# Attention begins with two of four chunks projected, and a block plan is moved out of an expert pass

## The chip, the core and the metric

The kernel runs on one core of a Trainium2 chip. The metric is the device time of one execution in microseconds (us); lower is better. PE is the matrix engine, DVE the vector engine, ACT the scalar engine, POOL the engine that issues the indirect transfers, SP the engine that issues most of the plain ones. The engines run their own instruction streams and meet at semaphores.

## The reference

The input x has 4 batches of 1024 tokens of width 128. Everything is float32.

```
x = x + 0.5 * ffn(layernorm(x))
x = x + attention(layernorm(x))        # causal, one head of width 128
x = x + 0.5 * ffn(layernorm(x))

ffn(x):  sel = sigmoid(x @ expert_sel.T)            # 64 experts
         the 4 largest of each token are its gates
         out = sum over those 4 of gate * relu(x @ keys[e]) @ values[e]
```

## The kernel before

The 4096 tokens are 32 tiles of 128. They are worked on in two halves of 16 tiles (`HT`); a half holds two batches ("rows" of attention, 8 tiles, `BT`, each), and a chunk is 4 tiles (`CH`). Both expert layers are computed by sorting: a *route* (lines 634 to 663 on PE, 1351 to 1420 on DVE) finds for each token its four experts and its four places in a buffer in device memory, POOL scatters the token rows there one column of 128 at a time (`scatter`, line 556), an *expert pass* (`experts`) runs over the sorted rows, and POOL gathers the results back (`gather`, line 573), which DVE adds up (`combine_pair`, line 1684, eight operations for two tiles). A pass handles 32 groups of 4 tiles of sorted rows; for a group PE does four transposes (line 776), four matmuls with the expert's keys (789) and four with its values (800), and DVE copies the keys of the experts concerned (1709). Passes 0 and 1 are the first layer's halves, passes 2 and 3 the second's, and attention for a half (`attend(0)`, `attend(1)`) stands between. Every engine has the whole program written out in one fixed order, and no scheduler moves anything; what decides is the order of the code and the semaphores. The last lines of each engine are this order:

```
route(1); rank_first(); experts(0); experts(1); attend(0); route(2); attend(1); route(3)
experts(2, begin=False); experts(3); the spreads and joins of the last half
```

`experts` has a `begin` part (the transposes of groups 0 and 1 and the first matmuls of group 0), which before stands for pass 2 inside route(3), and a `rest`. `UNROLLED[r]` is the number of groups at the end of pass r that are written out one by one; the groups ahead of them are a loop. Only a written-out group can have other work beside it.

**The block plan.** The last half's results are not gathered token by token but in blocks of 7 rows, and placed by matmuls (`join`, line 875). That needs tables: which blocks each tile has, where they lie, and a 0/gate matrix for each block row ("picks"). `plan_blocks(k)` builds them in 20 steps, k = 0 to 19, on PE and DVE. On DVE, steps 0 to 2 work out the gates of the half that pass 2 belongs to (16 searches of line 1556, then six operations on small tables); step 3 and step 6 are short chains on a 64x16 table; steps 7 and 8 each fill half of a large table (1619), steps 9 to 12 finish it (1624, four operations each), and steps 7 to 14 each copy one chart from PSUM (1639); step 17 writes the places; `pick_tile` is 7 operations of line 1656. On PE, step 0 is 16 small matmuls (828), steps 4 to 11 each make one chart (844, 845; two buffers, so a chart waits for the copy of the one two before it), steps 13 and 14 are the places (853), steps 16 and 17 and then `spread_two(c)` spread tables for two tiles (862), of which ACT copies a part (`gates_out`, 1247). Before, the 20 steps stand one behind each of the last 20 groups of pass 2, and two more spreads behind the first two groups of pass 3. `spread_two(2)` reuses the PSUM of `spread_two(0)`, so it waits for picks 0 and 1, and `spread_two(3)` for picks 2 and 3.

**Attention.** For a half there are four chunks to be normalised, transposed (612), and projected to Q, K and V (904, 905, 907; ACT and DVE take them out at 1176, 1179 and 1784). Then 16 steps j follow, one for each tile: scores (935), largest value on DVE (1816), exponential on ACT (1212), transpose (948, copied by ACT at 1223), weighted sum (958), and the result added on DVE (1869). A row has 8 tiles, so j = 0 to 3 need chunk 0 alone, j = 4 to 7 chunks 0 and 1, and so on. In between stand the statistics of the next route (`spread`: 4 operations of 1287 and six small ones), combines of gathered tiles, and the next route's own first parts. Before, chunks 0, 1 and 2 are projected ahead of j = 0 and chunk 3 at `LAST_AT = 2`.

## Time and profile before

| what | us |
|---|---|
| median of 3 runs (range) | 663.09 (662.53 to 664.18) |
| the profiled execution's own time | 663.98 |
| its span in the trace | 662.3 |
| PE busy in the span | 570.8 (86%) |
| POOL busy | 427.0 (64%) |
| DVE busy | 392.3 (59%) |
| ACT busy | 358.0 (54%) |

A busy share is an average over stages of different kinds: in the four expert passes PE is all but full, and in the routes and attention the engines wait for one another. The span is the trace's time from first to last instruction, and the execution's time is 1.7 us longer.

### The profile page before, as it was taken

To read this page: it belongs to the slowest core of one execution; us is meant where nothing else is said; L and a number is where in the kernel's file an instruction comes from. 1 tells how busy PE (TensorE), PEld (TensorE's weight loads), DVE (VectorE), ACT (ScalarE), POOL (GpSimd) and SP (SyncE) were. 2 spreads that over 40 slices of the span, in tenths; PEclk is the share of its full clock that TensorE was granted. 3 is DMA by queue.
4 is the path that set the end of the run, shared out by engine and by line. 5 is a ranking of instruction groups with operands and counts; after the bars stand their busy time and mean duration, and the time that the engine had idled before them with its cause. 6 is when DMAs were issued, how large, how long until landed. Compare 5 with 4: busy or idle time off the path is not lost.

```text
span 662.3 us, 15662 instructions
## 1 busy us (share of the span) xinstructions
PE 570.8 (86%) x4257; PEld 507.5 (77%) x4258; DVE 392.3 (59%) x1863; ACT 358.0 (54%) x724; POOL 427.0 (64%) x462
## 2 busy tenths in 40 slices
PE   2699859999989998788866679978999999999797
PEld 2598719999979987557653357757998989998796
DVE  7767573249524556647778635677367453665672
ACT  5275406776767766446443435554755556776500
POOL 3065457777437777777766767754777735777772
PEclk9998868999999999799985879987989999999989
DMA  8999967989689885211111111124877647999794
GB/s 324 391 406 349 371 258 245 287 271 297 227 259 285 271 269 188 65 55 52 52 48 36 53 44 53 52 78 151 283 239 232 212 163 239 287 276 269 213 355 165
DMA packets 86713, 138.67 MB, mean 209 GB/s; under 512 B 12288, under 2 KB 48128, under 8 KB 83456
## 3 DMA queue, kind: packets, MB, share of 16 engines
q1 hardware_dynamic: 70320, 98.85, 44.7%
q0 software_dynamic: 15616, 38.04, 17.9%
q10 hardware_dynamic: 720, 1.08, 0.4%
q8 instruction: 28, 0.46, 0.3%
q14 instruction: 29, 0.24, 0.1%
HBM read 65.31 MB, written 72.61 MB: 208 GB/s over the span
## 4 chain that ended last, share of the span: by engine, by line
PE 65%; DVE 11%; DMA 8%; issue 6%; POOL 5%; ACT 5%; SPq 0%; ACTq 0%; DVEq 0%; POOLq 0%
PE bank L789 18%; PE bank L800 16%; PE bank L776 8%; POOL yg L573 4%; PE bank L875 4%; DMA sorted_in<-yg,work 4%; PE bank L935 2%; DVE res L1684 2%; PE bank L958 2%; PE bank L745 2%; DMA xin<-sorted_in 2%; PE bank L624 2%; PE bank L948 1%; DMA sorted_out<-yout 1%; PE bank L904 1%
## 5 line engine op out<-in xcount | busy, mean ns | idle before, releaser
L573 POOL DMA_INDIRECT yg<-sorted_out,pos x192 | 186.1, 969 | 87.1 <-issue 85.9
L556 POOL DMA_INDIRECT sorted_in<-xln,pos x192 | 187.9, 979 | 79.7 <-issue 57.3
L1709 DVE COPY wk<-keys_sb 128x128 f32 x528 | 91.2, 253 | 115.1 <-PE bank L789 95.7
L789 PE MATMUL bank<-sxT,wk 128*128 128x128 f32 x1056 | 143.4, 280 | 5.4 <-ACT sxT L1136 4.2
L800 PE MATMUL bank<-vals_sb,hT 128*128 x1056 | 140.1, 276 | 0.1
L789 PEld LDWEIGHTS bank<-sxT,wk 128*128 128x128 f32 x1056 | 131.2, 195 | 7.9 <-ACT sxT L1136 5.9
L800 PEld LDWEIGHTS bank<-vals_sb,hT 128*128 128x128 f32 x1056 | 129.0, 193 | 0.8 <-issue 0.5
L1150 ACT COPY yout<-bank 128x512 f32<-128x512 f32 x132 | 77.4, 586 | 51.2 <-PE bank L800 36.3
L1136 ACT COPY sxT<-bank 128x512 f32<-128x512 f32 x132 | 77.8, 590 | 39.5 <-PE bank L776 38.0
L1142 ACT ACTIVATE hT<-bank 128x512 f32<-128x512 f32 x132 | 79.0, 599 | 37.0 <-PE bank L789 35.0
L776 PE MATMUL bank<-ident,xin 128*128 128x128 f32 x528 | 82.9, 282 | 7.4 <-DMA xin<-sorted_in 6.2
L1684 DVE SCALAR_TENSOR_TENSOR res<-yg,gate,res (+1 forms) x192 | 53.2, 347 | 34.6 <-DMA yg<-sorted_out,pos 34.6
L776 PEld LDWEIGHTS bank<-ident,xin 128*128 128x128 f32 x528 | 63.6, 145 | 12.2 <-issue 8.6
L542 POOL DMA_INDIRECT sorted_in<-yg,work x32 | 32.2, 1006 | 50.7 <-ACT yg L1127 45.0
L935 PE MATMUL bank<-work 128*128 128x512 f32 (+3 forms) x96 | 36.8, 494 | 7.2 <-DVE xin L1784 4.2
L1223 ACT COPY work<-bank 128x128 f32<-128x128 f32 (+7 forms) x32 | 20.4, 636 | 35.6 <-PE bank L948 35.6
L612 PE MATMUL bank<-ident,xln 128*128 128x128 f32 x96 | 18.4, 327 | 22.3 <-ACT xln L1071 10.2
L958 PE MATMUL bank<-xin,work 128*128 128x128 f32 x288 | 37.2, 275 | 0.0
L958 PEld LDWEIGHTS bank<-xin,work 128*128 128x128 f32 x288 | 34.5, 192 | 0.0
L948 PE MATMUL bank<-ident,work 128*128 128x128 f32 x144 | 21.7, 278 | 12.1 <-ACT work L1212 12.1
L612 PEld LDWEIGHTS bank<-ident,xln 128*128 128x128 f32 x96 | 13.2, 169 | 24.5 <-issue 11.6
L745 PE MATMUL bank<-xln,work 128*112 128x128 f32 x192 | 29.8, 308 | 2.4 <-ACT yg L1127 2.4
(221 smaller groups left out, 764.6 us busy)
## 6 DMA issues: line engine op xcount, KB each, us to landing
xin<-sorted_in SPq DMA_DIRECT2D x132, 256.0 KB
sorted_out<-yout SPq DMA_DIRECT2D x128, 256.0 KB
sorted_in<-work SPq DMA_DIRECT2D x17, 1024.0 KB, 14.4
keys_sb<-in_L_ffn_keys_dram SPq DMA_DIRECT2D x4, 1024.0 KB, 41.9
vals_sb<-in_L_ffn_values_dram SPq DMA_DIRECT2D x4, 1024.0 KB, 41.6
sorted_in<-xln,pos POOLq DMA_INDIRECT x192, 2.2
yg<-sorted_out,pos POOLq DMA_INDIRECT x192
res<-in_L_attn_x_dram SPq DMA_DIRECT2D x8, 256.0 KB, 9.0
```

The source lines that it names most:

```text
L556: nc.gpsimd.indirect_dma_start(out=Xs[h], out_offset=bass.IndirectOffsetOnAxis(ap=pos[:, t, k:k + 1], axis=0), in_=xln[:, t, :], in_offset ...
L573: nc.gpsimd.indirect_dma_start(out=yg[:, m % YR, k, :], out_offset=None, in_=Ys[h], in_offset=bass.IndirectOffsetOnAxis(ap=pos[:, h * HT + ...
L776: last = nc.tensor.transpose(bank01[:, s, q * P:(q + 1) * P], xin[:, u, q, :], ident[:, :])
L789: last = nc.tensor.matmul(bank23[:, s, q * P:(q + 1) * P], wk[:, u, q, :], sxT[:, s, q * P:(q + 1) * P], start=True, stop=True)
L800: last = nc.tensor.matmul(bank45[:, s, q * D:(q + 1) * D], hT[:, s, q * P:(q + 1) * P], vals_sb[:, bass.ds(e, 1), :].rearrange("p o d -> p ...
L935: last = nc.tensor.matmul(score_bank[j % 2][:, c, 0:n], QT[:, row, i * P:(i + 1) * P], KT[:, row, c * 512:c * 512 + n], start=True, stop=n ...
L958: last = nc.tensor.matmul(bank23[:, j % 2, 0:D], PT[:, j % 2, n * P:(n + 1) * P], V[:, row, n, :], start=(n == 0), stop=(n == i))
L1136: nc.scalar.copy(sxT[:, u % 2, :], bank01[:, u % 2, :]).then_inc(sxT_ready, 1)
L1142: nc.scalar.activation(hT[:, (u + 1) % 2, :], bank23[:, (u + 1) % 2, :], ACT.Relu).then_inc(h_ready, 1)
L1150: nc.scalar.copy(yout[:, u % 2, :, :].rearrange("p q d -> p (q d)"), bank45[:, u % 2, :]).then_inc(y_ready, 1)
L1684: ins = nc.vector.scalar_tensor_tensor(tile_of(res, at), row, gate[:, bass.ds(at, 1), k:k + 1].rearrange("p o d -> p (o d)"), tile_of(res, ...
L1709: last = nc.vector.tensor_copy(wk[:, s, q, :], keys_sb[:, bass.ds(e, 1), :].rearrange("p o d -> p (o d)"))
```

## The change

Three things are changed. First, all 20 steps of the block plan, the spreads 2 and 3, and the picks of tiles 1 to 3 stand together, between route(3) and pass 2, with nothing of the pass beside them; pass 2 then has only 4 groups written out, and its `begin` part comes behind the plan. Second, attention projects only chunks 0 and 1 ahead of j = 0; chunk 2 is projected inside j = 1 and chunk 3 inside j = 8, and the waits for Q, K and V are split so that each tile waits for its own chunk. Third, the work on DVE (and the matching part on ACT) that belongs to chunk 3 moves into j = 6: for the first half its last combine and its statistics, for the second half two combines and its statistics. The combines beside the first attention are at j = 7, 11 and 15 (three) where they were at j = 3, 6, 9 and 12, and route(2) and attention of the second half take what is left over.

```diff
-    UNROLLED = [5 * UN, UN, 5 * UN, UN]
+    UNROLLED = [5 * UN, UN, UN, UN]
+    PLAN_STEPS = 20
-    LAST_AT = 2
+    THIRD_AT, LAST_AT = 1, 8
...
@@ PE, route
-                if r == HALVES + 1:
-                    experts(HALVES, rest=False)
@@ PE, experts, step
-                    if r == LAST - 1 and g is not None and g >= NG - UNROLLED[r]:
-                        plan_blocks(g - (NG - UNROLLED[r]))
-                    if r == LAST and g in (0, 1):
-                        pe.wait_ge(picks_ready, BUILT // 2 * (g + 1))
-                        spread_two(BUILT // 2 + g)
@@ PE, attend
-                turn(0)
-                for c in range(1, final):
-                    turn(c)
-                    project(c - 1)
-                project(final - 1)
+                turn(0)
+                turn(1)
+                project(0)
+                project(1)
...
-                    if j in (0, LAST_AT + 2):
-                        upto_c = 2 * BC * pair + (final if j == 0 else 2 * BC)
-                        pe.wait_ge(q_ready, upto_c)
-                        pe.wait_ge(k_ready, upto_c)
-                        pe.wait_ge(v_ready, upto_c)
+                    if j == 0:
+                        pe.wait_ge(q_ready, first_c + 1)
+                        pe.wait_ge(k_ready, first_c + 1)
+                    elif j == CH:
+                        pe.wait_ge(q_ready, first_c + 3)
+                        pe.wait_ge(k_ready, first_c + 2)
...
-                    if j == LAST_AT:
-                        project(final)
...
+                    if j == THIRD_AT:
+                        project(2)
+                    elif j == LAST_AT:
+                        project(3)
                     weigh(j)
-                    if j == LAST_AT - 1:
-                        turn(final)
+                    if j == THIRD_AT - 1:
+                        turn(2)
+                    elif j == LAST_AT - 1:
+                        turn(3)
@@ PE, the order of the program
             route(3)
-            experts(2, begin=False)
+            for k in range(PLAN_STEPS):
+                plan_blocks(k)
+            for c in range(BUILT // 2, BUILT):
+                pe.wait_ge(picks_ready, 2 * (c - BUILT // 2 + 1))
+                spread_two(c)
+            experts(2)
@@ ACT, attend
+                    if j == BT - 2:
+                        spread_of(3)
@@ ACT, the order of the program
-            experts(2, begin=False)
+            for c in range(BUILT):
+                gates_out(c)
+            experts(2)
@@ DVE, attend
+                def last_chunk():
+                    if pair == 0:
+                        dve.wait_ge(combined, HT - LAG)
+                        spread_rows(1, 3 * CH, range(CH - LAG))
+                        for t in range(HT - LAG, HT, 2):
+                            combine_pair(t, t)
+                        dve.wait_ge(combined, HT)
+                        spread(ATT_BASE[0] + 3, 1, 3 * CH, first=CH - LAG)
+                    else:
+                        combine_next(4 * CH)
+                        attend_spread(pair, 3)
...
-                    if j == BT - 4:
+                    if j == BT - 2:
+                        last_chunk()
                         spread_chunk(0)
-                    elif j == BT - 3:
+                    elif j == BT - 1:
                         shifts(ROUTE_BASE[r], 0)
-                    elif j == BT - 1:
                         spread_chunk(1)
...
+                    if j == LAST_AT - 1:
+                        normalise_chunk(pair, 3)
                     if j + 2 < 2 * BT:
                         largest(j + 2)
@@ DVE, the order of the program
-            attend(0, lambda j: combine_next(min(j // 3 * 2, YR)))
+            attend(0, lambda j: combine_next((j - 3) // 4 * 2))
...
-            experts(2, begin=False)
-            experts(3, rest=False)
+            for k in range(PLAN_STEPS):
+                plan_blocks(k)
             for t in range(1, BUILT):
                 pick_tile(t)
-            experts(3, begin=False)
+            experts(2, begin=False)
+            experts(3)
```

The line numbers in the rows of the changed program are its own; they lie up to 11 from those of before. First place: PE, from the end of route(3) on. Before:

```order
L654 MATMUL bank<-runs,ones_b 128x512 x2
L657 MATMUL bank<-past,ones_b 1x128
L661 MATMUL bank<-start_d,tile_rows 128x512 x2
L776 MATMUL bank<-ident,xin 128x128 x8
L789 MATMUL bank<-sxT,wk 128x128 x4
```

and in the changed program:

```order
L658 MATMUL bank<-past,ones_b 1x128
L662 MATMUL bank<-start_d,tile_rows 128x512 x2
L822 MATMUL bank<-ones_b,runs 64x1 x16
L826 MATMUL bank<-restart,upto 64x16
L838 MATMUL bank<-left,mask 64x128
L839 MATMUL bank<-ident,nT 64x128
...
L847 MATMUL bank<-restart,lg 128x2 x16
L856 MATMUL bank<-work,lg 128x256 x8
L775 MATMUL bank<-ident,xin 128x128 x8
L788 MATMUL bank<-sxT,wk 128x128 x4
```

The plan's matmuls (steps 0, 3, 4 to 11, 13 and 14, 16 and 17, and the spreads 2 and 3) now stand ahead of the first transposes of pass 2.

Second place: DVE, the changed program, behind the last operations of route(3) (`pos` are the places of the scatter):

```order
L1358 SCALAR_TENSOR_TENSOR pos<-slot_tile,rank 128x48
...
L1567 MAX_INDEX topi<-top,lg 128x8 x16
...
L1630 TENSOR_TENSOR lg<-iota_j,restart 64x1024
L1650 COPY work<-bank 64x512
...
L1650 COPY work<-bank 64x512 x3
L1659 SCALAR_TENSOR_TENSOR left<-bank,block_keys 128x56
...
L1667 SCALAR_TENSOR_TENSOR work<-bank,left,nT 128x128 x28
L1766 UNCONDITIONAL_BRANCH
L1766 ISA
L1715 TENSOR_LOAD owner
```

Before, the same places (L1347) are followed at once by the loop of pass 2, which copies keys; now the whole plan and all 28 picks stand between them and that loop.

Third place: DVE inside the second half's attention, from the result of j = 6 (L1877) to the next `largest`. Before, only one small operation (L1291) stands between them:

```order
L1869 SCALAR_TENSOR_TENSOR res<-bank,rinv,res 128x128
L1291 TENSOR_TENSOR shift<-mean,rstd 128x4
L1816 TENSOR_REDUCE nmax<-bank 128x1
L1866 RECIPROCAL rinv<-rowsum 128x1
L1869 SCALAR_TENSOR_TENSOR res<-bank,rinv,res 128x128
```

and in the changed program:

```order
L1877 SCALAR_TENSOR_TENSOR res<-bank,rinv,res 128x128
L1695 SCALAR_TENSOR_TENSOR res<-yg,gate,res 128x128 x16
L1298 BN_STATS stats<-res 128x6 x4
...
L1293 SCALAR_TENSOR_TENSOR var<-dev,mdif 128x4
L1298 BN_STATS stats<-res 128x6 x4
...
L1293 SCALAR_TENSOR_TENSOR var<-dev,mdif 128x4
L1302 TENSOR_TENSOR shift<-mean,rstd 128x4
L1342 TENSOR_SCALAR xln<-res,rstd,shift 128x128 x4
L1820 TENSOR_REDUCE nmax<-bank 128x1
L1874 RECIPROCAL rinv<-rowsum 128x1
L1877 SCALAR_TENSOR_TENSOR res<-bank,rinv,res 128x128
```

Two combines, two sets of statistics and the normalising of chunk 3 now stand between the result of j = 6 and the largest value of j = 9, in DVE's order.

## Rows read from the trace of the kernel before

**Rows 1.** Windows from:to, length, busy us of each engine, PE clock, DMA share, GB/s

```profile
340.00:358.00 18.00, 8.55 (x40) 4.85 (x40) 15.89 (x81) 5.64 (x16) 12.58 (x12) 0.60 0.16 45
457.00:484.00 27.00, 26.83 (x242) 26.62 (x241) 14.46 (x96) 20.16 (x36) 20.64 (x21) 1.00 0.85 267
```

**Rows 2.** Timeline of PE, pass 2: start, length, engine, line, operation

```profile
451.07 1.97 PE L776 MATMUL bank<-ident,xin 128*128 128x128 f32 x8
...
461.62 1.06 PE L800 MATMUL bank<-vals_sb,hT 128*128 x8
...
483.85 1.06 PE L800 MATMUL bank<-vals_sb,hT 128*128 x8
...
541.87 2.10 PE L800 MATMUL bank<-vals_sb,hT 128*128 x16
```

**Rows 3.** Groups of PE's instructions, 483 to 560: busy us, mean ns

```profile
L844 PE MATMUL bank<-left,mask 128*64 128x128 bf16 x16 | 5.3, 332 | 0.0
L845 PE MATMUL bank<-ident,nT 128*64 128x128 f32 x16 | 4.8, 299 | 0.0
L862 PE MATMUL bank<-work,lg 64*128 64x256 f32 x16 | 4.5, 402 | 0.0
L853 PE MATMUL bank<-restart,lg 64*128 64x2 f32 x32 | 3.9, 249 | 0.0
```

**Rows 4.** Timeline of DVE, end of route(3) and the plan

```profile
456.45 0.21 DVE L1347 SCALAR_TENSOR_TENSOR pos<-slot_tile,rank 128x48 uint32<-128x48 int32 x1
...
478.41 0.15 DVE L1584 TENSOR_SCALAR restart<-block_keys 128x1 f32<-128x1 f32 x1
...
487.89 0.17 DVE L1604 CAST restart<-restart 64x16 bf16<-64x16 int32 x1
...
538.10 1.90 DVE L1656 SCALAR_TENSOR_TENSOR work<-bank,left,nT 128x128 f32<-128x128 f32 x7 [5.60 <-ACT nT L1247]
```

**Rows 5.** Groups of DVE's instructions, 478 to 547

```profile
L1709 DVE COPY wk<-keys_sb 128x128 f32 x82 | 14.2, 254 | 17.4 <-PE bank L789 15.4 <-issue 1.8
L1656 DVE SCALAR_TENSOR_TENSOR work<-bank,left,nT 128x128 f32<-128x128 f32 x28 | 7.4, 336 | 5.6 <-ACT nT L1247 5.6
L1639 DVE COPY work<-bank 64x512 f32<-64x512 f32 x8 | 5.4, 680 | 2.2 <-PE bank L845 2.1
L1624 DVE SCALAR_TENSOR_TENSOR lg<-iota_j,restart,lg 64x128 f32<-64x128 f32 x16 | 4.5, 337 | 0.0
...
L1619 DVE TENSOR_TENSOR lg<-iota_j,restart 64x1024 f32<-64x1024 f32 x2 | 2.4, 1205 | 0.0
```

**Rows 6.** Timeline of POOL, its start on the scatter for pass 3 and later

```profile
454.62 0.95 POOL L556 DMA_INDIRECT sorted_in<-xln,pos  x1 [11.76 <-DVE pos L1347]
...
550.10 0.97 POOL L573 DMA_INDIRECT yg<-sorted_out,pos  x1 [12.91 <-issue]
...
626.12 0.95 POOL L585 DMA_INDIRECT vals_sb<-sorted_out,restart  x1 [0.95 <-issue]
```

**Rows 7.** Timeline of DVE and PE, attention of the second half

```profile
359.08 2.20 DVE L1684 SCALAR_TENSOR_TENSOR res<-yg,gate,res 128x128 f32<-128x128 f32 x8
...
375.39 0.46 PE L935 MATMUL bank<-work 128*128 128x128 f32 x2 [0.88 <-DVE xin L1784]
...
385.81 2.07 PE L904 MATMUL bank<-nT,wT 128*128 128x512 f32 x2 [0.68 <-ACT nT L1034]
...
392.28 1.32 PE L935 MATMUL bank<-work 128*128 128x512 f32 x4 [0.99 <-DVE xin L1784]
```

**Rows 8.** Timeline of DVE, results of j = 6 and j = 9, statistics between

```profile
408.33 0.35 DVE L1869 SCALAR_TENSOR_TENSOR res<-bank,rinv,res 128x128 f32<-128x128 f32 x1 [1.94 <-PE bank L958]
...
411.10 0.87 DVE L1287 BATCH_NORM_STATS2 stats<-res 128x6 f32<-128x128 f32 x4
...
412.70 0.55 DVE L1816 TENSOR_REDUCE nmax<-bank 128x1 f32<-128x384 f32 x1
...
415.35 0.35 DVE L1869 SCALAR_TENSOR_TENSOR res<-bank,rinv,res 128x128 f32<-128x128 f32 x1 [0.91 <-PE bank L958]
```

More of the change, by code:

```diff
@@ L1153, in step @@
                             act.dma_start(Ys_g[r][g], yout[:, u % 2, :, :]).then_inc(y_stored[u % 2], 16)
-                    if r == LAST - 1 and g is not None and g - (NG - UNROLLED[r]) in (16, 17):
-                        gates_out(g - (NG - UNROLLED[r]) - 16)
-                    if r == LAST and g in (0, 1):
-                        gates_out(BUILT // 2 + g)
                     if r == 1 and g == NG - 2:
@@ L1184, in attend @@
                 rows_of = lambda c: normalise(base + c, c % 2, HT + c * CH)
-                turned_of = lambda c: copy_turned(base + c, c % 2, bank01[:, c % 2, :])
+                turned_of = lambda c: copy_turned(base + c, c % 2, bank01[:, min(c, 1), :])
                 if pair == 0:
-                    for c in range(final):
-                        turned_of(c)
-                        if c:
-                            project_out(c - 1)
+                    turned_of(0)
+                    turned_of(1)
                 else:
                     act.wait_ge(scattered[1], 16 * TOP * HT)
-                    for c in range(final + 2):
-                        if c >= 2:
-                            turned_of(c - 2)
-                        if c >= 3:
-                            project_out(c - 3)
-                        if 1 <= c <= final:
-                            rows_of(c - 1)
-                        if c < final:
-                            spread_of(c)
-                project_out(final - 1)
+                    spread_of(0)
+                    rows_of(0)
+                    spread_of(1)
+                    rows_of(1)
+                    turned_of(0)
+                    turned_of(1)
+                project_out(0)
+                project_out(1)
+                if pair == 1:
+                    spread_of(2)
                 def exps(j):
@@ L1730, in step @@
                         plan_first(g - (NGR[r] - UNROLLED[r]))
-                    if r == LAST - 1 and g is not None and g >= NG - UNROLLED[r]:
-                        plan_blocks(g - (NG - UNROLLED[r]))
                 def pair_after(g):
@@ L1784, in values_out @@
                     nc.vector.tensor_tensor(V[:, c // BC, (c % BC) * CH:(c % BC + 1) * CH, :],
-                                            (place_v[c % 2] if c < final else bank01[:, 1, :]).rearrange("p (q d) -> p q d", d=D),
+                                            place_v[c].rearrange("p (q d) -> p q d", d=D),
                                             bv_r[:, :].unsqueeze(1).to_broadcast([P, CH, D]), ALU.add).then_inc(v_ready, 1)
                 if pair == 0:
-                    normalise_chunk(0, final - 1)
-                    for c in range(final - 1):
-                        values_out(c)
-                    dve.wait_ge(combined, HT - LAG)
-                    spread_rows(final % 2, final * CH, range(CH - LAG))
-                    for t in range(HT - LAG, HT, 2):
-                        combine_pair(t, t)
-                    values_out(final - 1)
-                    dve.wait_ge(combined, HT)
-                    spread(ATT_BASE[0] + final, final % 2, final * CH, first=CH - LAG)
+                    normalise_chunk(0, 2)
                 else:
@@ L1803, in attend @@
                     attend_spread(pair, 2)
[L1804 to L1811 removed]
+                    dve.wait_ge(scattered[1], 16 * TOP * HT)
+                values_out(0)
+                values_out(1)
+                def last_chunk():
[9 more added lines that the diff above has]
+                        attend_spread(pair, 3)
                 def largest(j):
```

70 lines of the change are left out of this document (38 added, 32 removed).

## The prediction

> **What bounds the kernel now.** I read the page first, then the windows by stage, then the timelines of PE, DVE and POOL around the two places that change. The table's 86% for PE is an average of two kinds of stage. In the middle of pass 2 PE is busy for 26.8 of 27 us at full clock, and DVE for 14.5 of the same 27; in a route PE is busy for 8.6 of 18 us at 0.60 of the clock while DVE is busy for 15.9 [rows 1]. So in an expert pass every matmul that is not the pass's own lengthens it, and DVE has room; in a route it is DVE, with its handovers to PE and ACT, that sets the pace. The reader should see the same in the timeline of pass 2: a group takes (483.85 - 461.62) / 10 = 2.22 us while nothing stands beside the pass, and much more in its last 20 groups [rows 2].
>
> Behind pass 2 the end is set by POOL. Its gather of the half starts at 550.10, after 12.91 us of idleness, runs 60 instructions of about 1.25 us, and the block gathers that feed the joins start at 626.12 [rows 6]. Pass 3 runs beside it. So the time after pass 2 is a constant here: what moves the end of pass 2 moves the end of the kernel, and what only shortens pass 3 gives nothing, beyond a fraction of the 0.95 us that POOL is idle at 626.
>
> **The plan: what pass 2 gets back.** From the values of group 12 at 483.85 to those of group 30 at 541.87 are 18 groups in 58.0 us [rows 2]. Without the plan they take 18 x 2.22 = 40.0, less 0.4 since group 30 has no transposes ahead of it. That returns 58.0 - 39.6 = 18.4 us. It is PE work, as it should be with PE full: 8 charts of two matmuls and two transposes (lines 844 and 845, 5.3 + 4.8 us with overlap), 3.9 us of places, two of the four spreads at 1.1 [rows 3], the 16 small ones of step 0, and a little for a clock below full. If the low clock near 485 stays, only 17 us return; I take 18.5. The two spreads in pass 3 (2.3 us) fall there too, but POOL hides them: I take 0.5 for them.
>
> **The plan: what it costs alone.** In the changed program DVE begins the plan when it has written the last places of route(3), which is 456.45 + 0.21 = 456.66 [rows 4]; PE stands still from 451.07 on, where its transposes of pass 2 begin now [rows 2], apart from the plan's own small matmuls. The path from 456.66, with the durations of before:
>
> - Steps 0 to 3 on DVE: 478.41 to 488.06 is 9.65 us [rows 4], less three sets of four key copies that lie between (4 x 14.2 / 82 = 0.69 each [rows 5]): 7.6.
> - The handover to PE and back, and step 6: five dependent small operations, as in step 3. The row for one is 0.17 [rows 4], about 0.2 with its wait, so 1.0, and 0.5 for the handover: an estimate of 1.5.
> - Steps 7 to 12: 2.4 (line 1619) + 4.5 (line 1624) + six chart copies of 0.68 [rows 5]: 11.0. PE makes a chart in 1.2 us beside them, and a step on DVE takes 1.8, so DVE sets this.
> - Steps 13 and 14: two more copies, 1.4, and about 0.8 of waiting for the last chart, since nothing but the copies is left on DVE: 2.2.
> - The places on PE, 3.9 for both [rows 3], of which 0.7 lies beside the last copy: 3.2. The tables from them on DVE: 0.6.
> - The first spread, 1.1 [rows 3], and ACT's copy, an estimated 0.6, then 28 picks in one run, 7.4 [rows 5], then the last spread, 1.1, which waits for picks 2 and 3: 10.2. Spreads 1 and 2 and ACT's other copies lie beside the picks.
>
> That is 36.3 us and ends at 493.0, so pass 2 starts 493.0 - 451.1 = 41.9 later. These are PE durations at full clock. Now PE has only some 17 us of work in more than 40, less than the share at which the clock read 0.60 [rows 1]. At half clock the PE pieces on the path (0.8 + 3.9 + 1.1 + 1.1, 6.9) double: 48.8. I take 47, nearer the low clock because the nearest row, the route, is there. The first steps of the pass keep their price: its first transposes, 8 instructions in 1.97 us, are already slow today [rows 2].
>
> The Trainium skill, TensorE: Matmul & The Clock Gate, What's actually happening, has PE at 1.2 GHz when idle and 2.4 GHz when busy, with nothing between. By that rule in its strict form the whole plan is slow and costs 48.8 instead of 47; the trace's 0.60 is an average that says mostly slow.
>
> What is queued behind the plan: on PE all of pass 2, on ACT its copies, on DVE the key copies (groups 0 and 1 are already staged in attention). SP's loads of the first groups are there anyway, as POOL ended the scatter of that half at 454.62 - 11.76 = 442.9 [rows 6]. POOL's scatter for pass 3 starts behind the places of route(3), at 454.62 as now, beside the plan instead of beside pass 2, and is needed only at its end. Nothing that bounds the kernel uses the 47 us.
>
> **Attention.** Two terms that nearly cancel. The start comes earlier: scores of j = 0 wait today for V of chunk 2 at 375.39, and those of j = 4 for V of chunk 3 at 392.28, with PE's projection from 385.81 exposed [rows 7]. One chunk's transposes, projection and V less stand ahead of j = 0. Such a piece is the 6.5 us from 385.81 to 392.28 at a low clock and about half of that at full; I take 5 us for the first half and, with a combine and a set of statistics less ahead of it too, 6 for the second. For j = 4 it is another 3 to 4.5, since the scores no longer wait for V and half of chunk 2's projection lies beside DVE and ACT: 8 and 10.5 by j = 6.
>
> Then DVE stops. Between the result of j = 6 and the largest value of j = 9 it has now almost nothing; from result 6 to result 9 are 7.0 us [rows 8]. The change puts there, in the second half, two combines (2 x 2.2 [rows 7]), two statistics (411.10 to 412.70, 1.6 each [rows 8]) and the normalising of chunk 3 (1.3, an estimate: five operations of about 0.27, as a combine takes for each of its eight): 8.9 us. In the first half it is one combine less but another at j = 7. ACT has its statistics of chunk 3 at j = 6 in its own order, so it waits too, and PE's transposes of chunk 3 wait for the normalising. Behind that come the statistics of j = 7, ACT's copies of Q and K (1.4, an estimate from the 0.68 that DVE takes for a copy of that width [rows 5]), an exponential and a transpose: result 9 comes about 15.6 us after result 6, not 7.0, a loss of 8.5 in each half. The first half also ends with a combine at j = 15 (2.2) ahead of route(2), and saves one in the middle (0.5). So the first half: -8 + 8.5 + 2.2 - 0.5 = +2; the second: -10.5 + 8.5 = -2. Term: 0, from -5 (DVE's burst half hidden) to +5 (the early start not carried to j = 6). POOL is no help: its scatter for pass 2 has to end before pass 2, and that now has 40 us to spare.
>
> **Sum.** +47 - 18.5 - 0.5 + 0 = +28. Against the profiled span of 662.3 that is 690.3; the profiled execution took 1.7 more than its span, 663.98, and lies 0.9 over the median of the runs. On the median: 663.1 + 28 = 691.
>
> **Rivals.** (1) *PE stays fast in the plan and attention gains 5*: 41.9 - 18.5 - 0.5 - 5 = +18, 681. For it: no row shows the clock of just this mix of small matmuls. Against: the route's 0.60 [rows 1]. Chance 0.13. (2) *DVE's burst at j = 6 is dearer than what starts earlier, by 5 in all, and the plan is slow throughout*: 48.8 - 17 + 5 = +37, 700. Chance 0.17. (3) *The other side: the plan is hidden and the kernel gets faster.* The mechanism would be that pass 2 could not start before some other thing anyway, POOL's scatter of its rows. It would have to end at 493 - 18.4 = 475 or later for the plan to be free; it ended at 442.9 [rows 6], and pass 2 now begins at 451.07 with its rows there. Then only the 18.4 us would count, and attention: 645. It needs the scatter 30 us later, and attention's start cannot push it so. Chance 0.02. (4) *The plan stands mostly beside DVE work that waits anyway, no change*: pass 2 would have to be bound by DVE today, so that more than 18.4 returned; DVE's 14.5 of 27 [rows 1] excludes it. Chance 0.02.
>
> The forecast has 0.66. The range for 8 in 10 takes in the bounds of both unknown terms nearly to their ends: 681 to 700. About 0.3% (2 us) is what a measurement of this kernel can tell from no change: faster 0.02, same 0.02, slower 0.96.
>
> **What would show the steps.** In the new profile: the first key matmuls of pass 2 some 42 to 49 us later than the end of route(3), with PE nearly empty in between and its clock near 0.5 to 0.6; the picks as one run of 28; all of pass 2 at 2.22 us a group; POOL's gather starting 28 us later than 550 and 76 us from it to the block gathers, as now; in each attention the result of j = 3 some 8 us earlier in its stage and a gap of about 15 us between the results of j = 6 and j = 9. The prediction is wrong if the plan alone takes well under 36 us from the last places of route(3), because DVE's small operations are quicker with nothing between, or if POOL's 60 gathers do not set the end behind pass 2.

## The result, and the profile after

| | before | after |
|---|---|---|
| median of the runs, us | 662.82 (662.53 to 664.18) | 690.32 (688.74 to 693.32) |
| profiled execution, us | 663.98 | 688.74 |
| its span, us | 662.3 | 687.0 |
| mean granted clock of PE | 0.935 | 0.903 |

The changed kernel is slower: ratio 1.041, 95% interval 1.038 to 1.044. The forecast was 691, 681 to 700. The profiled execution of after is the fastest of its runs, so the traces differ by 24.7 us and the medians by 27.5; the 2.8 us between them stand in no trace. A few executions of e1 (2 of 12), e3 (2 of 6) and e5 (1 of 8) were over 1.5% above the fastest of their kernel; the ratios below leave them out, the medians hold them.

The 24.7 us can be followed in four readings of the trace. First PE in the changed kernel, from the end of route(3) to group 30 of pass 2 (start, length, engine, line, operation; in brackets the idle time ahead and what ended it):

```profile
447.33 1.03 PE L662 MATMUL bank<-start_d,tile_rows 64*128 64x512 bf16 x2
448.29 2.08 PE L822 MATMUL bank<-ones_b,runs 128*64 128x1 bf16 x16
461.29 0.22 PE L826 MATMUL bank<-restart,upto 64*64 64x16 bf16 x1 [10.92 <-DVE restart L1615]
...
473.88 6.99 PE L847 MATMUL bank<-restart,lg 64*128 64x2 f32 x32
481.56 3.78 PE L856 MATMUL bank<-work,lg 64*128 64x256 f32 x8 [0.70 <-DVE restart L1662]
487.98 2.07 PE L856 MATMUL bank<-work,lg 64*128 64x256 f32 x4 [2.64 <-DVE work L1667]
491.60 2.07 PE L856 MATMUL bank<-work,lg 64*128 64x256 f32 x4 [1.54 <-DVE work L1667]
493.60 1.97 PE L775 MATMUL bank<-ident,xin 128*128 128x128 f32 x8
...
499.35 1.06 PE L799 MATMUL bank<-vals_sb,hT 128*128 x8
...
526.03 1.06 PE L799 MATMUL bank<-vals_sb,hT 128*128 x8
...
565.61 1.65 PE L799 MATMUL bank<-vals_sb,hT 128*128 x12
```

Route(3) ends at 448.29 where it ended at 451.07 [rows 2]. The plan then stands alone for 493.60 - 448.29 = 45.3 us. The places take 6.99 us instead of 3.9, a spread 2.07 instead of 1.1 [rows 3]. From the values of group 12 (526.03) to those of group 30 (565.61) are 39.6 us, where 58.0 were [rows 2]: 18.4 come back.

The same stretch by windows (from:to, length, busy us of each engine, clock of PE, DMA share, GB/s) shows what the clock did:

```profile
448.30:453.90 5.60, 2.07 (x17) 1.98 (x16) 5.30 (x29) 0.00 (x0) 2.72 (x3) 0.50 0.44 133
453.90:461.30 7.40, 0.01 (x1) 0.01 (x1) 6.96 (x47) 0.00 (x0) 5.57 (x7) 0.50 0.34 120
461.30:473.90 12.60, 11.21 (x34) 5.31 (x34) 11.44 (x30) 0.00 (x0) 9.86 (x10) 0.50 0.14 48
473.90:481.00 7.10, 6.97 (x33) 6.88 (x32) 0.78 (x2) 0.00 (x0) 5.27 (x7) 0.50 0.14 49
481.00:493.60 12.60, 7.85 (x17) 4.83 (x17) 8.99 (x40) 1.30 (x6) 9.55 (x11) 0.50 0.15 51
501.00:526.00 25.00, 25.00 (x227) 25.00 (x226) 7.83 (x44) 18.94 (x35) 19.18 (x20) 1.00 0.88 272
538.00:561.00 23.00, 23.00 (x209) 23.00 (x209) 6.46 (x41) 17.17 (x31) 0.00 (x0) 1.00 0.71 228
```

The clock is 0.50 in all of the plan, the lower level of 1.2 GHz, and 1.00 in the two windows taken inside pass 2. The first 5.2 us of the pass still have the lower one, as its start had in before:

```profile
493.60:498.80 5.20, 5.20 (x25) 4.98 (x25) 0.78 (x4) 2.58 (x6) 3.98 (x5) 0.50 0.52 159
```

DVE is busy for 11.44 of 12.60 us while the charts are made and for 0.78 of 7.10 while the places are: the path passes from the one engine to the other.

POOL, the two starts that set the end:

```profile
573.83 0.98 POOL L574 DMA_INDIRECT yg<-sorted_out,pos  x1 [40.10 <-issue]
...
650.22 0.95 POOL L586 DMA_INDIRECT vals_sb<-sorted_out,restart  x1 [1.01 <-issue]
```

The gather starts 23.7 us later than in [rows 6], the block gathers 24.1 later, with the same 76 us between them; the rest of the kernel takes 36.8 instead of 36.2. POOL was idle for 40.10 us ahead of the gather instead of 12.91, so it didn't cause the loss.

Last, DVE in the attention of the second half, the burst behind the result of j = 6:

```profile
392.65 0.35 DVE L1877 SCALAR_TENSOR_TENSOR res<-bank,rinv,res 128x128 f32<-128x128 f32 x1 [2.80 <-PE bank L960]
392.92 4.28 DVE L1695 SCALAR_TENSOR_TENSOR res<-yg,gate,res 128x128 f32<-128x128 f32 x16
...
400.63 1.23 DVE L1342 TENSOR_SCALAR xln<-res,rstd,shift 128x128 f32<-128x128 f32 x4
...
402.18 0.35 DVE L1877 SCALAR_TENSOR_TENSOR res<-bank,rinv,res 128x128 f32<-128x128 f32 x1
...
408.45 0.69 DVE L1792 TENSOR_TENSOR xin<-bank,bv_r 128x512 f32<-128x512 f32 x1 [3.45 <-PE bank L900]
...
411.67 0.35 DVE L1877 SCALAR_TENSOR_TENSOR res<-bank,rinv,res 128x128 f32<-128x128 f32 x1
```

Result 6 comes 15.7 us earlier than in [rows 8] (392.65 against 408.33), and result 9 only 3.7 earlier (411.67 against 415.35): 19.0 us lie between them instead of 7.0.

### The profile page after: what moved, and what is told of

Same layout as the page of the kernel before. It is cut to its first block, busy times and chain, and to the rows that moved or that the text cites. A ratio compares the mean times of both kernels' runs of the same rounds, so it can differ in the third digit from the quotient of the medians.

```text
span 687.0 us, 15762 instructions
## 1 busy us (share of the span) xinstructions
PE 577.5 (84%) x4254; PEld 515.0 (75%) x4258; DVE 393.2 (57%) x1867; ACT 354.8 (52%) x720; POOL 429.3 (62%) x462
## 4 chain that ended last, share of the span: by engine, by line
PE 62%; DVE 14%; DMA 13%; issue 4%; ACT 4%; POOL 2%; SPq 1%; DVEq 0%; ACTq 0%; POOLq 0%
PE bank L788 15%; PE bank L799 14%; PE bank L775 8%; DMA sorted_in<-yg,work 6%; PE bank L869 4%; PE bank L933 4%; DMA sorted_out<-yout 3%; PE bank L960 3%; DVE res L1695 2%; PE bank L950 2%; DMA xin<-sorted_in 2%; PE bank L744 2%; POOL yg L574 2%; PE bank L613 2%; PE bank L625 1%
## 5 line engine op out<-in xcount | busy, mean ns | idle before, releaser
L557 POOL DMA_INDIRECT sorted_in<-xln,pos x192 | 190.0, 989 | 68.1 <-issue 57.9
L1161 ACT COPY yout<-bank 128x512 f32<-128x512 f32 x132 | 77.4, 586 | 53.5 <-PE bank L799 32.8
L543 POOL DMA_INDIRECT sorted_in<-yg,work x32 | 30.8, 962 | 50.1 <-ACT yg L1138 44.7
L1820 DVE TENSOR_REDUCE nmax<-bank 128x1 f32<-128x128 f32 (+7 forms) x32 | 24.0, 754 | 15.5 <-PE bank L936 15.5
## 6 DMA issues: line engine op xcount, KB each, us to landing
vals_sb<-in_L_ffn_values_dram SPq DMA_DIRECT2D x4, 1024.0 KB, 41.9
```

Of the source, the lines that this page charges most:

```text
L557: nc.gpsimd.indirect_dma_start(out=Xs[h], out_offset=bass.IndirectOffsetOnAxis(ap=pos[:, t, k:k + 1], axis=0), in_=xln[:, t, :], in_offset ...
L1161: nc.scalar.copy(yout[:, u % 2, :, :].rearrange("p q d -> p (q d)"), bank45[:, u % 2, :]).then_inc(y_ready, 1)
```

## The experiments

To compare kernels whose first 260 us are the same but vary by some 3 us from run to run, each trace is cut at the same five points. All in us of the profiled execution; the medians are those of the timed runs, the ratios those to the kernel before, timed in the same round (its medians there: 662.9 for e1 to e4, 663.5 for e5 to e8, 663.3 for e9 to e11). A -0.1 means that the first transposes begin within the length of route(3)'s last matmuls.

| kernel | last values of pass 1 | to end of route(3) | to first transposes of pass 2 | to POOL's gather | to block gathers | to the end | median | ratio, 95% interval |
|---|---|---|---|---|---|---|---|---|
| before | 262.2 | 189.0 | -0.1 | 99.0 | 76.0 | 36.2 | 662.8 | |
| after | 262.4 | 185.9 | 45.2 | 80.2 | 76.4 | 36.8 | 690.3 | 1.041, 1.038 to 1.044 |
| e1 attention alone | 261.1 | 188.4 | 3.9 | 99.1 | 76.3 | 35.8 | 667.1 | 1.004, 1.001 to 1.007 |
| e2 plan alone | 260.5 | 190.5 | 45.3 | 79.8 | 76.4 | 35.8 | 692.0 | 1.043, 1.039 to 1.047 |
| e3 plan with fillers | 260.6 | 186.5 | 48.0 | 79.8 | 76.2 | 37.4 | 690.8 | 1.037, 1.033 to 1.042 |
| e4 gates early | 261.1 | 191.0 | 39.3 | 80.0 | 76.6 | 36.7 | 686.2 | 1.033, 1.029 to 1.037 |
| e5 e1, burst split, combines as before | 260.2 | 183.3 | 3.8 | 96.3 | 76.0 | 36.8 | 657.3 | 0.989, 0.986 to 0.993 |
| e6 e1, burst split | 261.5 | 176.0 | 9.1 | 99.1 | 77.0 | 38.3 | 659.5 | 0.995, 0.992 to 0.998 |
| e7 before, step 0 tripled | 259.6 | 188.3 | -0.1 | 104.1 | 77.4 | 36.0 | 668.9 | 1.010, 1.006 to 1.014 |
| e8 after, step 0 tripled | 261.0 | 187.7 | 45.3 | 81.2 | 76.5 | 38.5 | 690.6 | 1.041, 1.036 to 1.045 |
| e9 e1, split and combines mixed | 259.2 | 174.6 | 5.2 | 98.8 | 76.2 | 36.6 | 653.6 | 0.986, 0.983 to 0.988 |
| e10 after, burst split | 262.0 | 175.0 | 45.4 | 79.2 | 76.3 | 36.4 | 675.2 | 1.018, 1.015 to 1.022 |
| e11 before, key copies in halves | 260.1 | 192.2 | -0.1 | 99.6 | 76.4 | 36.4 | 666.4 | 1.004, 1.002 to 1.007 |

**e1, the changed attention alone.** The changed kernel with the plan put back into the last 20 groups of pass 2:

```
-    UNROLLED = [5 * UN, UN, UN, UN]
-    PLAN_STEPS = 20
+    UNROLLED = [5 * UN, UN, 5 * UN, UN]
...
+                    if r == LAST - 1 and g is not None and g >= NG - UNROLLED[r]:
+                        plan_blocks(g - (NG - UNROLLED[r]))
```

> The changed attention (two chunks ahead, chunk 3 inside j = 6 to 8, combines at 7, 11, 15), with the block plan back inside pass 2 as before. Theory A (what the two traces show: route(3) ends 2.8 us earlier in the changed kernel, and all of the rest is the plan): 2.8 us faster than before, about 660, with the gap from the result of j = 6 to that of j = 9 at 16 and 19 us against 7.5 and 7.0 before, and j = 6 reached 9 and 16 us earlier. Rival B (route(3) is earlier in the changed kernel only because nothing of pass 2 begins inside it, so that attention itself gained nothing): 663, no change.

Neither: 0.4% slower than before, although route(3) ends 0.6 us earlier after pass 1 (188.4 against 189.0). PE found the rows of pass 2 missing; and POOL had lost time in the first attention:

```profile
325.58 0.94 POOL L573 DMA_INDIRECT yg<-sorted_out,pos  x1 [4.82 <-DVE res L1699]
339.52 0.94 POOL L573 DMA_INDIRECT yg<-sorted_out,pos  x1 [4.26 <-DVE res L1699]
342.72 0.94 POOL L573 DMA_INDIRECT yg<-sorted_out,pos  x1 [2.25 <-issue]
...
364.92 0.99 POOL L556 DMA_INDIRECT sorted_in<-xln,pos  x1 [0.30 <-issue]
...
448.31 0.96 POOL L556 DMA_INDIRECT sorted_in<-xln,pos  x1 [0.30 <-issue]
452.96 0.96 POOL L556 DMA_INDIRECT sorted_in<-xln,pos  x1 [3.69 <-DVE pos L1362]
```

The gather of the other half fills a ring of eight tiles, which DVE's combines empty. With the combines at j = 7, 11 and 15 POOL stands for 4.82 and 4.26 us at L1699, the combine. The scatter for pass 2 then starts at 364.92 instead of 359.12 and is 64 instructions in a row until 449.3, where it ended at 442.9 before; PE's first transposes follow at 453.42, 4.1 us behind it, after 3.94 us of idleness. So a cause that no step of the prediction had: POOL's ring.

**e2, the plan alone.** The attention of before, the plan moved: the other half of the diff.

```
-    UNROLLED = [5 * UN, UN, 5 * UN, UN]
+    UNROLLED = [5 * UN, UN, UN, UN]
+    PLAN_STEPS = 20
...
+            for k in range(PLAN_STEPS):
+                plan_blocks(k)
```

> The kernel before with the block plan alone moved out of pass 2, attention as before. Theory A (plan costs 45.3 us of PE's wait and gives back 18.9 inside pass 2): +27 us, about 690, pass 2's values of group 0 at about 502 and its groups at 2.22 us. Rival B (attention is the part that costs, by its stop at j = 6, and the plan is worth about +20): about 683. Rival C (the two parts interact, since an earlier attention makes the plan's start earlier but POOL's scatter for pass 3 then runs into it): over 693.

692.0, as theory A had it within 2 us: the move of the plan makes the whole loss, 45.3 us for 19.2 returned.

**e3, the plan with PE kept busy.** In the changed kernel 128x512 matmuls whose result nobody reads: 40 behind step 0, two or three behind the chart steps, nine ahead of each of the last spreads.

```
             for k in range(PLAN_STEPS):
                 plan_blocks(k)
+                if k == 0:
+                    filler(40)
+                elif 5 <= k < 12:
+                    filler(2)
...
             for c in range(BUILT // 2, BUILT):
+                filler(9)
```

> The changed kernel with filler matmuls on PE (bf16, 128x512, into a PSUM bank that nobody reads) wherever PE waits in the plan: 40 behind step 0, two between charts, three ahead of the tables of DVE, nine ahead of each of the last two spreads. Theory A (the plan's matmuls ran at half clock because PE was nearly idle: places 7.0 us instead of 3.9, spreads 2.1 instead of 1.1, and the first groups of pass 2 slow): granted clock near 1.0 in the plan, plan shorter by 5 us and pass 2's start by 1, so about 6 us faster than the changed kernel, 684. Rival B (the clock does not follow small fillers, or the fillers stand in the way of the plan's own matmuls): within 1 us of the changed kernel, or slower, by up to 4.

```profile
452.40:460.00 7.60, 7.46 (x32) 3.16 (x31) 7.22 (x49) 0.00 (x0) 5.77 (x7) 0.94 0.36 122
460.00:473.00 13.00, 12.55 (x39) 5.55 (x41) 10.96 (x31) 0.00 (x0) 10.09 (x10) 0.64 0.13 46
473.00:480.00 7.00, 6.86 (x39) 5.61 (x38) 1.33 (x2) 0.00 (x0) 5.34 (x6) 0.74 0.18 59
480.00:493.00 13.00, 12.67 (x33) 5.42 (x34) 9.06 (x40) 1.30 (x6) 9.96 (x11) 0.58 0.15 50
```

```profile
475.12 5.12 PE L847 MATMUL bank<-restart,lg 64*128 64x2 f32 x32
...
491.97 2.12 PE L856 MATMUL bank<-mask,before 128*128 128x512 bf16 x9
...
494.02 1.13 PE L861 MATMUL bank<-work,lg 64*128 64x256 f32 x4
```

In these windows of e3 the clock is 0.94, then 0.64, 0.74 and 0.58, though PE is busy for 12.55 of 13.00 us. The places, part of them at the full clock, took 5.12 us instead of 6.99, and the last spread 1.13 instead of 2.07. But the plan took 48.0 us, 2.8 more than without fillers: the fillers between the charts stood ahead of charts that DVE waited for, so that the picks ended 1.3 us later in the plan, and the nine ahead of the last spread (2.12 us) kept it from starting behind them. That is rival B; it doesn't settle what the plan would cost at full clock; it shows that busy time alone did not hold the clock here.

**e4, the gates early.** Steps 0 to 2 of the plan on DVE moved to j = 2 to 5 of the second attention.

```
-                    gates(LAST - 1, (0,))
-                elif k == 1:
-                    gates(LAST - 1, (1,))
-                elif k == 2:
-                    gates(LAST - 1, (2, 3))
...
+                if j in (2, 3, 4, 5):
+                    gates(LAST - 1, (j - 2,))
```

> The changed kernel with the gates of the half that pass 2 belongs to (plan steps 0 to 2 on DVE, 6.0 us from 454.2 to 460.2 in the changed trace) worked out at j = 2 to 5 of the second attention. Theory A (the plan alone is one dependent path that begins with DVE, so what leaves it comes off the total, and DVE has room at those steps): plan 6.0 us shorter, attention 1 to 2 us longer, in all 4 to 5 us faster than the changed kernel, 685 to 686. Rival B (PE's charts or ACT's tables end the plan, not DVE's first part): no change, 690. Rival C (attention takes all of it back): no change, but with route(3) ending 6 us later.

686.2. The plan is 5.9 us shorter (39.3), and route(3) ends later by 2.6 to 5.1 us than in the four traces of the changed attention with the same burst (185.9 to 188.4): a part of what DVE does ahead of the plan is paid for in attention. How large a part the runs don't fix: the medians are 4.1 us apart, as theory A had it, the two traces only 2.3.

**e5, burst split and combines as before**, on e1. The last chunk's work spread over j = 3 to 6, and the ring served as in the kernel before, with the pair of tiles 14 and 15 ahead of j = 0 and ten tiles combined by the end of route(2):

```
-                        combine_next(YR)
+                        combine_next(YR + 2)
...
+                if pair == 0:
+                    dve.wait_ge(combined, HT - LAG)
+                    for t in range(HT - LAG, HT, 2):
+                        combine_pair(t, t)
...
+                    elif pair == 1 and j in (BT - 5, BT - 4):
+                        combine_next(3 * CH + 2 * (j - BT + 6))
+                    elif pair == 1 and j == BT - 3:
+                        attend_spread(pair, 3)
...
-                    if j == LAST_AT - 1:
+                    if j == LAST_AT - 2:
                         normalise_chunk(pair, 3)
...
-            attend(0, lambda j: combine_next((j - 3) // 4 * 2))
+            attend(0, lambda j: combine_next(min(j // 3 * 2, YR)))
```

> The changed attention without the plan's move (the plan is back in pass 2). The work of the last chunk is taken apart over j = 3 to 6 (in the second half combines at j = 3 and 4, spread at j = 5), and the other half's combines stand as in the kernel before: the pair of tiles 14 and 15 ahead of j = 0, then j = 3, 6, 9 and 12, ten tiles by the end of route(2). Theory A (the run with the changed attention alone lost its 2.8 us because combines at j = 7, 11 and 15 held POOL's ring of eight tiles, so that the scatter for pass 2 ended some 6 us later): POOL waits for the ring at most 3 us in the first attention instead of 11, the scatter for pass 2 ends before 444, pass 2's first transposes follow route(3)'s last matmul by less than 2 us, and the whole takes 3 to 7 us less than the kernel before (656 to 660). Theory B (the early start is worth nothing by itself; whatever DVE does earlier it does not do later): within 0.3% of the kernel before or above it, 662 to 668.

657.3, 1.1% faster than before, as theory A had it in time and in POOL's waits: one of 2.02 us was left in the first attention. A was wrong in one number: pass 2 followed route(3) by 3.8 us, not by less than 2. 2.7 of the 6 us lie in pass 2 (96.3 against 99.0), which this edit doesn't touch. The scatter for pass 2 started at 361.02, after POOL had waited 6.75 us for the positions of route(2), since the first attention, with the pair and four combines of the other half in it, is longer.

**e6, burst split only**, on e1: the last chunk's work apart as in e5, but its first-half pair of tiles 14 and 15 at j = 3, eight tiles combined by the end of route(2), and the other half's combines at j = 7, 11 and 15 as in e1.

> The changed attention with the plan in pass 2, and only the last chunk's work taken apart (first half: combine at j = 3, spread at j = 5; second half: combines at j = 3 and 4, spread at j = 5; normalising at j = 6); the other half's combines stay at j = 7, 11 and 15. Theory A (POOL's ring is what costs): result 6 to result 9 shortens from 19.0 to about 12 us in the second attention and route(3) ends 2 to 5 us earlier than at 447, but POOL waits for the ring as before, pass 2's loads come when they came, and the time stays at 665 to 668. Theory C (DVE's burst at j = 6 is what costs): 660 to 662, since pass 2 starts with route(3)'s end.

659.5, and both theories had a part of it. From result 6 to result 9 of the second half are 9.8 us instead of 18.5 in e1, and from pass 1 to the end of route(3) 12.4 us less than in e1 (176.0 against 188.4), more than either theory had. Then PE waits:

```profile
436.53 1.03 PE L661 MATMUL bank<-start_d,tile_rows 64*128 64x512 bf16 x2
446.61 1.73 PE L776 MATMUL bank<-ident,xin 128*128 128x128 f32 x7 [9.04 <-issue]
```

Between route(3)'s last matmuls and pass 2's first transposes of e6 are 9.04 us of idleness: the scatter for pass 2 started at 360.45 (e1: 364.92), and that, not route(3), sets the start. So the burst was worth 12 us, of which POOL let some 7 through (192.3 to 185.1 us from pass 1 to pass 2).

**e7 and e8, the plan's 16 small matmuls of step 0 issued three times**, once in pass 2 (on before), once in the plan alone (on after):

```
-                    for t in range(HT):
+                    for t in 3 * list(range(HT)):
```

> The kernel before (plan in the last 20 groups of pass 2), with the plan's 16 matmuls of step 0 issued three times, so 32 matmuls of 128x1 more (the result is the same). In the trace of before the 16 take 2.05 us. Theory A (PE bounds pass 2, each matmul that isn't the pass's own lengthens it): +4.1 us, 667, and POOL's gather starts at 554 instead of 550. Theory B (the last 20 groups wait for DVE's steps, and PE has slack): less than +1.5 us.

> The changed kernel with the same 32 more matmuls in step 0, which now stand between route(3) and pass 2. Theory A (there PE has nothing to do; they run from 450.3 to 454.4, and DVE begins the plan at 453.8 anyway and needs them only at its second small operation): within 1 us of the changed kernel, 689 to 691. Theory B (the plan alone is a chain of PE too): +4 us, 694.

A in both. In pass 2 the 48 take 5.92 us where the 16 took 2.08, and the stretch from the first transposes to POOL's gather grows by 5.1 us (99.0 to 104.1), 1.3 more than the 3.8 of the matmuls themselves. The windows behind them, of before and then of e7, show where the rest may come from:

```profile
486.90:490.30 3.40, 3.40 (x17) 3.40 (x17) 1.46 (x8) 1.19 (x2) 2.70 (x3) 0.50 0.62 203
486.90:493.70 6.80, 6.80 (x37) 6.79 (x37) 1.70 (x9) 2.18 (x4) 5.18 (x6) 0.50 0.30 95
```

The clock is at the lower level for 3.4 us behind the 16 small matmuls and for 6.8 us behind the 48, with PE busy all the time. Standing alone they take the same 5.92 us and cost nothing: 45.3 us to pass 2 as in after, 690.6 against 690.3. The same PE work is paid in full in a stage that PE bounds, and nothing of it shows at the start of pass 2 where PE only waited.

**e9, between e5 and e6**: on e6, the pair of tiles 14 and 15 at j = 2, the other half's combines at j = 4, 8, 11 and 14, and ten tiles combined by the end of route(2).

```
-                        combine_next(YR)
+                        combine_next(YR + 2)
...
-            attend(0, lambda j: combine_next((j - 3) // 4 * 2))
+            attend(0, lambda j: combine_next(2 * sum(j >= at for at in (4, 8, 11, 14))))
```

> The changed attention with the plan in pass 2, the last chunk's work taken apart (in the first half the pair of tiles 14 and 15 at j = 2, spread at j = 5; in the second half combines at j = 3 and 4, spread at j = 5), and the other half's combines at j = 4, 8, 11 and 14, ten tiles by the end of route(2). It stands between the two last versions: of them one had POOL's ring served and a first attention 8 us longer, the other a short first attention and POOL held by 3.58 + 2.26 us. Both found pass 2 waiting for its rows (3.8 and 9.0 us). Theory A (what binds is when POOL's scatter for pass 2 ends, and that needs both the ring and the first attention short): the scatter ends 2 to 4 us earlier than at 443, total 653 to 657. Theory B (the two gains exclude each other: each combine put early lengthens the first attention by its 2.2 us): like the version with the old combine places, 656 to 660.

653.6, A: 1.4% faster than before and the fastest of all. The scatter for pass 2 starts at 352.33 and ends at 434.9. In its POOL timeline what is left of the ring's waits:

```profile
332.38 0.95 POOL L573 DMA_INDIRECT yg<-sorted_out,pos  x1 [1.83 <-issue]
337.55 0.94 POOL L573 DMA_INDIRECT yg<-sorted_out,pos  x1 [0.30 <-DVE res L1699]
...
352.33 1.08 POOL L556 DMA_INDIRECT sorted_in<-xln,pos  x1 [0.30 <-issue]
```

PE still waits 5.21 us for rows at the start of pass 2, so a next gain could lie in POOL's transfers ahead of it; no run tried that.

**e10, the changed kernel with the burst split**, the same edit as e6:

> The changed kernel (plan alone) with only the last chunk's work taken apart: first half combine at j = 3, spread at j = 5; second half combines at j = 3 and 4, spread at j = 5; normalising at j = 6. With the plan in pass 2 this edit let route(3) end some 9 us earlier than in the changed attention as it is, of which all was lost waiting for the rows of pass 2. Theory A (standing alone, the plan hides POOL's scatter, so that the end of route(3) is what moves the end): the whole 8 to 10 us is gained, 680 to 683. Theory B (the rows bind here too): 2 to 3 us gained as with the plan in pass 2 (7.6 there), 686 to 689.

675.2, more than A expected: 15 us on the medians and 12.8 on the spans. Pass 2 starts at 482.31 instead of 493.60. With the plan between route(3) and pass 2 POOL's scatter is hidden, and all of the 11 us that attention and route(3) gain arrive at the end. This also measures what the change had lost there.

**e11, each key copy of pass 2 as two of 64 columns**, on before:

```
+                        parts = 2 if r == 2 else 1
+                        w = D // parts
+                        for c in range(parts):
+                            last = nc.vector.tensor_copy(wk[:, s, q, c * w:(c + 1) * w],
+                                                         keys_sb[:, bass.ds(e, 1), c * w:(c + 1) * w].rearrange("p o d -> p (o d)"))
```

> The kernel before with each key copy of pass 2 done as two copies of 64 columns, so 4 more DVE instructions per group, 256 in the pass (the result is the same). Between 461.6 and 483.8 DVE is busy for 11.6 of 22.2 us in the kernel before; with 80 more of some 0.1 us it would be 17 to 20. Theory A (PE bounds pass 2, DVE's work is hidden beside it): within 1.5 us of the kernel before. Theory B (DVE's copies are close to the bound, so that the plan's DVE steps would have counted too): 4 us more or over.

In the first part of the pass (458 to 480) DVE is busy for 14.65 of 22 us, less than both theories assumed, against 10.09 in before; from 483 to 538 for 36.65 against 27.51 of 55. From the first transposes to the gather are 99.6 us, 0.6 more. In the pass theory A holds; the whole is 2.9 us slower by its ratio (1.002 to 1.007), more than A's 1.5. The profiled execution shows 0.6 in the pass and 3.2 between pass 1 and the end of route(3). A little of the edit lies there, as the key copies of pass 2's first two groups are made in the second attention (2.39 us for 16 instead of 1.22 for 8); whether the rest is of this kernel or of the run stays open.

## Why the prediction held, step by step

| step of the sum | predicted | measured |
|---|---|---|
| plan alone | +47 (41.9 to 48.8) | +45.2 to 45.4 in four kernels |
| back from pass 2 | -18.5 | -18.4 from group 12 to 30; -18.8 to the gather, -19.2 in e2 |
| pass 3's spreads | -0.5 | not seen: +0.4 from the gather to the block gathers |
| attention and route(3) | 0 (-5 to +5) | -3.1 in the pair of traces |
| end of the kernel | 0 | +0.6 |
| start of the trace | | +0.3 |
| sum | +28 | +24.7 in the traces, +27.5 in the medians |

The mechanism held: a plan that is paid in full where it stands alone, and pass 2 giving back only PE's own work. That the medians lie within 0.5 us of the forecast is luck. The terms as measured add up to 24.7, and two of them came close through errors that cancel.

**The bound.** That PE's own work in pass 2 counts and DVE's doesn't is what e7 and e11 show: 32 more matmuls +5.1 us in the pass, DVE 9 us busier in 55 for +0.6. Rival 4 is excluded by them as by the 18.4.

**The plan.** The step was good to 2 us, by two errors of opposite sign. The clock was 0.50 throughout, not a little above; that alone would have given 48.8. Its reason, that PE has too little work there for the clock, doesn't hold as it was put: PE was busy for 28.1 of the 45.3 us (windows of after) and had 0.50, in the route for 8.6 of 18 and had 0.60 (a part of the 28.1 is the low clock's own doing, as it lengthens PE's work). And the path at that clock took 39.8 us (453.80 to 493.60) instead of the 43.2 worked out. What is less lies here: from the start of the plan to the first chart table 8.6 us for 9.1, and from there to the tables from the places 19.1 for 21.7. The places took 6.99 us and not twice 3.9. The largest part, 1.5 us, is a way of adding DVE's durations that the timeline of after corrects:

```profile
466.87 0.68 DVE L1650 COPY work<-bank 64x512 f32<-64x512 f32 x1
467.48 1.12 DVE L1635 SCALAR_TENSOR_TENSOR lg<-iota_j,restart,lg 64x128 f32<-64x128 f32 x4
468.52 0.68 DVE L1650 COPY work<-bank 64x512 f32<-64x512 f32 x1
469.12 1.12 DVE L1635 SCALAR_TENSOR_TENSOR lg<-iota_j,restart,lg 64x128 f32<-64x128 f32 x4
```

A step is 1.65 us from start to start (466.87 to 468.52), while its durations by mean of one add up to 0.68 + 4 x 0.34 = 2.0: instructions that don't wait for each other overlap by some 0.07 us each. Steps 7 to 12 took 9.5 us (462.36 to 471.82) for 11.0. The last stretch, spread, 28 picks, spread, took 12.1 us for 12.4.

The clock of 0.50 stands in all five windows of the plan, also in those where the row has PE busy for 11.21 of 12.60 and 6.97 of 7.10 us; e3 has 0.64 over 13 us with PE busy for 12.55. So the busy time in a trace's row is not enough to tell which rate PE is at. By the Trainium skill, TensorE: Matmul & The Clock Gate, What's actually happening, PE runs at 1.2 GHz when idle and at 2.4 GHz when busy, with nothing between. The trace agrees where PE waits (0.50 with 0.01 of 7.40 us busy), but not in the windows at 0.50 with PE all but busy, and there the measurement decides. Its strict form was the better guess for the plan's clock.

**Attention.** The term 0 missed by 3 us, inside its bounds, and its two parts stood as follows. The early start was predicted at 8 us by j = 6 of the first half, where result 6 came 9.4 us earlier (297.76 against 307.12), and at 10.5 us by j = 6 of the second; there it was 15.7 us in the trace of after, of which the first half had already given 1.3. The burst was predicted to make 15.6 us of the stretch from result 6 to result 9; it was 15.9 in the first half (297.76 to 313.67) and 19.0 in the second. The second half's two combines were counted (4.28 us for the 4.4 of the prediction); a wait of 3.45 us for PE's projection, ahead of the values at 408.45, was not. As both parts were larger, the difference stayed small. e6 and e10 show that they could be parted: with the burst split the early start is kept, and route(3) ends 12.4 and 10.9 us earlier after pass 1 than with the burst. No run parts the early projection from the split waits for Q, K and V.

The pair of traces says -3.1; over the four traces with the attention of before (188.3 to 192.2) and the four with that of after (185.9 to 188.4) it is -2.9, the spread being as large.

**POOL.** "POOL is no help: its scatter for pass 2 has to end before pass 2, and that now has 40 us to spare" holds for the changed kernel, where e10's gain arrives in full. It holds because of the plan alone. The prediction did not see that with the combines moved the ring stays full and POOL waits for it (4.82 + 4.26 us in e1). Without the plan that hides it, the scatter for pass 2 sets the start: from its last instruction's end to the first transposes are 4.1 us in e1, 4.0 in e5, 4.2 in e6 and 4.2 in e9, against 8.2 in before, where route(3) sets it. So in e1 the attention that is shorter by 3 us over the traces ends in a kernel slower by 3.

**The rivals.** Of rival 1 the fast clock didn't come, and attention gave 3 in the traces instead of its 5. Of rival 2 the low clock came and the dearer attention didn't. Rival 3 had its mechanism in the wrong kernel: the scatter does bind pass 2's start, by 4 to 9 us, in e1, e5, e6 and e9, and never beside the plan.

## What to carry to other kernels

Work taken out of a stage that its engine fills returned what it took of that engine, and cost its whole chain of handovers where nothing stood beside it: here 19 us for 45. So a plan of small dependent steps is first tried beside a long pass. Before work is moved together on one engine, look for who waits for what stood between: the burst at j = 6 took 11 to 12 of the 13 to 14 us by which the stretch to the end of route(3) is shorter without it, and POOL's full ring then held pass 2 back. With both taken apart the attention half of this change is 1.4% faster than the kernel before. Two executions of one program may differ by 3 us ahead of the place that is studied, so differences are read between marks near it.

## What the runs showed that was not expected

- PE's clock was granted at 0.64 over 13 us in which the row shows PE busy for 12.55 (e3), and at 1.00 over 25 us with it busy for 25.00 (after).
- In pass 2 the clock is 0.97 over the 58 us with the plan beside it in before and 1.00 in e5, whose stretch to the gather is 2.7 us shorter than those of before, e1 and e6 with the same work (96.3 against 99.0 to 99.1). The lower level of before lies behind the plan's 16 small matmuls (486.90 to 490.30), which stand in e5 as well. What kept the clock up in that one trace is open.
- POOL's indirect transfers come every 1.26 us whatever stands beside them, but now and then one takes 2.4 to 3.1 us instead of 0.96 (443.87 and 3.01 in after), so that 64 take 82 to 84 us from first to last.
